# Sending the query maxima of an attention kernel by DMA: query by query in cross attention, as whole turned rows in self attention

## What was changed

In the long call, the turning matmuls, the PSUM place and ScalarE's copies are gone: SP sends, for each unit, eight transfers, each of 128 two-byte elements (one per partition of `nm`) into 128 neighbouring elements of one row of `qst`. In the short call the turning stays; ScalarE copies the turned rows with one instruction into a buffer `srow`, and one transfer sends both rows into `qst`. The first scores of a unit wait for `rows_in` instead of `shift_ready`. SP now issues loads two (long) or three (short) units ahead, between the rows. The step constants differ.

```diff
-            EARLY, TURN_AT, COPY_AT, TURN_O_AT = 4, 10, KT + 1, KT + 4
-            pv_at = [3, 3] + [t + 2 for t in range(2, KT)]
+            EARLY, TURN_AT, COPY_AT, TURN_O_AT = 5, 8, KT + 2, KT + 3
+            pv_at = [t + 3 for t in range(KT)]
         else:
             pairs = list(range(2))
-            EARLY, TURN_AT, COPY_AT, TURN_O_AT = 2, 0, 4, 5
+            EARLY, TURN_AT, COPY_AT, TURN_O_AT = 4, -1, 4, 6
...
-        order = [("row", 0)]
+        order = [] if long else [("row", u) for u in turn_first]
         for s in range(STEPS):
             order.append(("step", s))
-            if s in turn_at:
+            if s in turn_at and not long:
                 order.append(("row", turn_at[s]))
...
+        ROW_DMAS = 4 * QT if long else 1
+        LOADS_AHEAD = 2 if long else 3
...
             @block.sync
             def _(sp):
-                for u in range(UNITS):
+                def load(u):
...
+                def rows(u):
+                    if long:
+                        sp.wait_ge(max_done, u + 1)
+                        with nc.allow_non_contiguous_dma(reason="maxima of 128 queries a column, turned into a row"):
+                            for hh in range(2):
+                                for x in range(2 * QT):
+                                    sp.dma_start(qst[64 * hh:64 * hh + 1, u % RING, x // QT, (x % QT) * P:(x % QT + 1) * P],
+                                                 nm[:, u % 2, x, 64 * hh:64 * hh + 1]).then_inc(rows_in[u % 2], 16)
+                        return
+                    sp.wait_ge(shift_ready, u + 1)
+                    sp.dma_start(qst[0:65:64, u % RING, :, :].rearrange("p j n -> p (j n)"), srow[0:65:64, u % 2, :]).then_inc(rows_in[u % 2], 16)
+
+                for u in range(LOADS_AHEAD):
+                    load(u)
+                for u in range(UNITS):
+                    rows(u)
+                    if u + LOADS_AHEAD < UNITS:
+                        load(u + LOADS_AHEAD)
+                for h in range(2):
+                    sp.wait_ge(rows_in[h], ROW_DMAS * 16 * (UNITS // 2))
...
                     if t == 0:
-                        pe.wait_ge(shift_ready, 2 * u + 2)
+                        pe.wait_ge(rows_in[u % 2], ROW_DMAS * 16 * (u // 2 + 1))
...
-                    if s in turn_at:
+                    if s in turn_at and not long:
                         turn_max(turn_at[s])
...
                 def rows(u):
                     act.wait_ge(max_row, u + 1)
-                    r = u % RING
-                    for hh in range(2):
-                        act.activation(qst[64 * hh:64 * hh + 1, r, :, :].rearrange("p j n -> p (j n)"),
-                                       psum[64 * hh:64 * hh + 1, slot(("row", u)), :], ACT.Copy).then_inc(shift_ready, 1)
+                    wait(act, rows_in[u % 2], 16 * (u // 2))
+                    act.activation(srow[:, u % 2, :], psum[0:65, slot(("row", u)), :], ACT.Copy).then_inc(shift_ready, 1)
...
-                            wait(dve, max_row, u - 1)
+                            wait(dve, rows_in[u % 2], ROW_DMAS * 16 * (u // 2))
```

More of the change, by code:

```diff
@@ L201, in build_program @@
     rows_cleared = sem("rows_cleared")
+    rows_in = [sem("rows_in0"), sem("rows_in1")]
     with nc.Block() as block:
@@ L1059, in attention @@
     def attention(bufs, NK, k_dram, v, o_tok):
-        kst, qst, probs, mp, nm, oT, rec, zeros = bufs
+        kst, qst, probs, mp, nm, oT, rec, zeros, srow = bufs
         KTS = key_tiles(NK)
@@ L1095, in attention @@
                 pv_steps[KT * u + pv_at[t]].append((u, t))
-        turn_at = {KT * (u - 1) + TURN_AT: u for u in range(1, UNITS)}
+        turn_at = {KT * (u - 1) + TURN_AT: u for u in range(1, UNITS) if KT * (u - 1) + TURN_AT >= 0}
+        turn_first = [u for u in range(UNITS) if u not in turn_at.values()]
         copy_at = {KT * u + COPY_AT: u for u in range(UNITS)}
         turn_o_at = {KT * u + TURN_O_AT: u for u in range(UNITS)}
-        order = [("row", 0)]
+        order = [] if long else [("row", u) for u in turn_first]
         for s in range(STEPS):
             order.append(("step", s))
-            if s in turn_at:
+            if s in turn_at and not long:
                 order.append(("row", turn_at[s]))
@@ L1127, in wait_slot @@
                 if kind == "row":
-                    eng.wait_ge(shift_ready, 2 * (n + 1))
+                    eng.wait_ge(shift_ready, n + 1)
                 else:
@@ L1220, in _ @@
                 for u, g in max_first:
-                    if u == 1 and g == 0:
-                        turn_max(0)
+                    if g == 0 and u - 1 in turn_first and not long:
+                        turn_max(u - 1)
                     max_pair(u, g)
+                for u in turn_first if not long else ():
+                    if ("max", u + 1, 0) not in [("max", *x) for x in max_first]:
+                        turn_max(u)
                 for s in range(LAST + 1):
@@ L1249, in copy_o @@
                     act.activation(oT[:, u % 2, :], psum[:, AB, 0:S], ACT.Copy).then_inc(o_copied, 1)
-                rows(0)
+                for u in turn_first if not long else ():
+                    rows(u)
                 for s in range(LAST + 1):
@@ L1259, in _ @@
                                        ACT.Exp, scale=HD ** -0.5).then_inc(exp_done, 1)
-                    if s in turn_at:
-                        rows(turn_at[s])
                     if s in copy_at:
                         copy_o(copy_at[s])
+                    if s in turn_at and not long:
+                        rows(turn_at[s])
             @block.vector
@@ L1587, in build_program @@
     zeros = sb(st, "zeros", [65, 2 * S], BF16)
-    bufs = (kst, qst, probs, mp, nm, oT, rec, zeros)
+    srow = sb(st, "srow8", [65, 2, 2 * S], BF16)
+    bufs = (kst, qst, probs, mp, nm, oT, rec, zeros, srow)
     def operand_buffers(st, tag):
```

## The computation

```python
def _attn(q, k, v, mask):
    scores = jnp.einsum('bqhd,bkhd->bhqk', q, k) / np.float32(np.sqrt(HD))
    scores = jnp.where(mask[:, None, None, :], jnp.float32(-jnp.inf), scores)
    w = jax.nn.softmax(scores, axis=-1)
    return jnp.einsum('bhqk,bkhd->bqhd', w, v)
for i in range(NL):                       # NL = 6
    ...                                   # q, k, v of the normalised x, rotated
    x = x + _attn(q, k, v, src_mask).reshape(B, L, D) @ so_w[i].T
    ...                                   # k, v of the context, 1601 keys
    x = x + _attn(q, k, v, ctx_mask).reshape(B, L, D) @ co_w[i].T
    h = jax.nn.gelu(xn @ f1_w[i].T + f1_b[i], approximate=False)
    x = x + (h @ f2_w[i].T + f2_b[i])
```

## Baseline

| | |
|---|---|
| median of the runs | 4791.17 us |
| the profiled execution's own time | 4824.81 us |
| its span in the profile | 4822.9 us |
| PE, DVE, ACT, POOL busy | 77%, 64%, 54%, 15% of the span |
| PE matmuls | 3719.6 us, 33692 instructions |
| DVE | 3076.4 us, 6261 instructions |
| ACT | 2596.0 us, 3527 instructions |
| DMA queue q1 | 238410 packets, 231.48 MB, 19.5% of 16 engines |

### Its profile

The page is one execution under the profiler, slowest core; times in us unless marked ns, Lnnn a source line. Parts: engine busy times, 40 slices in busy tenths (PEclk is TensorE's granted clock), DMA queues, the critical chain, the costliest instruction groups (busy, mean ns, idle before and its releaser), DMA issues. The chain is left out here.

```text
span 4822.9 us, 87128 instructions
## 1 busy us (share of the span) xinstructions
PE 3719.6 (77%) x33692; PEld 1735.0 (36%) x33692; DVE 3076.4 (64%) x6261; ACT 2596.0 (54%) x3527; POOL 747.3 (15%) x736
## 2 busy tenths in 40 slices
PE   5999999958676886578765886758866788658879
PEld 2555555525432233322322223322233223232236
DVE  4666666651357974489555993569745895559931
ACT  3555555443244774367552773547734576527743
POOL 2433333410121001300013001110013000130000
PEclk9999999967787997889977997779978899779989
DMA  1000000012123212412114221242123221242201
GB/s 51 5 10 13 1 5 1 1 60 76 59 67 84 44 29 72 112 39 44 30 58 116 50 43 49 57 97 46 33 71 97 49 50 25 63 116 43 50 20 31
DMA packets 238821, 237.14 MB, mean 49 GB/s; under 512 B 23438, under 2 KB 209482, under 8 KB 237258
## 3 DMA queue, kind: packets, MB, share of 16 engines
q1 hardware_dynamic: 238410, 231.48, 19.5%
HBM read 137.55 MB, written 93.43 MB: 48 GB/s over the span
## 5 line engine op out<-in xcount | busy, mean ns | idle before, releaser
L1258 ACT ACTIVATE probs<-psum 128x1024 f32<-128x1024 f32 x1472 | 1468.7, 1024 | 547.9 <-PE psum L1194 537.5
L1273 DVE TENSOR_REDUCE mp<-psum 128x1 f32<-128x400 f32 (+1 forms) x3072 | 1602.8, 570 | 185.8 <-PE psum L1164 158.2
L1164 PE MATMUL psum<-kst,qst 57*128 57x400 bf16 (+1 forms) x3072 | 548.7, 352 | 376.3 <-DVE mp L1273 298.1
L1207 PE MATMUL psum<-probs,v_ctx 128*9 128x256 f32 (+1 forms) x9984 | 762.5, 385 | 1.5 <-ACT probs L1258 1.5
L1194 PE MATMUL psum<-qst,kst 57*128 57x256 bf16 (+1 forms) x5888 | 603.2, 285 | 54.4 <-ACT probs L1258 42.1
L798 DVE TENSOR_REDUCE mp<-psum 128x2 f32<-128x928 f32 (+1 forms) x256 | 287.5, 1123 | 303.9 <-PE psum L617 303.3
L311 POOL TENSOR_SCALAR rstd<-mv 128x2 f32<-128x2 f32 x84 | 18.8, 224 | 2927.9 <-DVE mv L337 2927.5
L1194 PEld LDWEIGHTS psum<-qst,kst 57*128 57x128 bf16 (+1 forms) x5888 | 181.8, 97 | 663.6 <-issue 417.7
L1242 ACT ACTIVATE qst<-psum 1x512 bf16<-1x512 f32 x416 | 241.4, 580 | 298.5 <-PE psum L1180 293.5
L1286 DVE TENSOR_REDUCE nm<-psum 128x2 bf16<-128x512 f32 x448 | 290.2, 693 | 169.9 <-PE psum L1171 167.3
L1164 PEld LDWEIGHTS psum<-kst,qst 57*128 57x128 bf16 x3072 | 153.3, 94 | 601.2 <-DVE mp L1273 463.2
(11 more groups left out here) (199 smaller groups left out, 4727.8 us busy)
## 6 DMA issues: line engine op xcount, KB each, us to landing
kst<-k_ctx_parts SPq DMA_DIRECT2D x192, 350.2 KB
qst<-q_parts SPq DMA_DIRECT2D x416, 56.0 KB
k_ctx_parts<-hi_layers SPq DMA_DIRECT2D x72, 300.0 KB, 4.5
k_ctx_parts<-mid_layers SPq DMA_DIRECT2D x72, 200.0 KB, 3.8
kst<-k_self_parts SPq DMA_DIRECT2D x192, 56.0 KB
q_parts<-hi_layers SPq DMA_DIRECT2D x24, 384.0 KB, 2.6
l_moe_w<-in_L_w SPq DMA_DIRECT2D x32, 256.0 KB, 2.7
W<-in_layers SPq DMA_DIRECT2D x7, 1155.0 KB
```

What stands on the lines that cost most here:

```text
L1164: mm = pe.matmul(psum[:, bank(n + hh), 0:cut[c + 1] - cut[c]], qst[rows, r, j, qt * P:(qt + 1) * P], kst[rows, r, j, cut[c]:cut[c + 1]], s ...
L1207: mm = pe.matmul(psum[VW * c:VW * c + VC, AB, 0:S], v[0:n, b, t, 4 * quad + c, :], probs[0:n, m % NP, (2 * hh + j) * S:(2 * hh + j + 1) * ...
L1258: act.activation(probs[0:n, s % NP, :], psum[0:n, slot(("step", s)):slot(("step", s)) + 2, :].rearrange("p a n -> p (a n)"), ACT.Exp, scal ...
L1273: dve.tensor_reduce(mp[:, u % 2, 2 * j + qt, hh, c:c + 1], psum[:, bank(n + hh), 0:cut[c + 1] - cut[c]], op=ALU.max, axis=AX.X).then_inc(m ...
```

## Timing with the edit

Slower: a run takes 14.2% more time than it did.

The changed kernel takes 5469.56 us (median of 4 runs, 5460.76 to 5486.24) against 4791.37 us before: a ratio of 1.142, 95% interval 1.139 to 1.145, slower by 678 us. Its profiled execution spans 5469.8 us, 646.9 us more than the one of before.

A forecast was written before the change was run, and what follows sets the result against it. VectorE was taken to bound cross attention, busy 85.55 of 92 us. Cross saving, cross starts, self saving and self starts gave 4791 - 48 + 18 - 34 + 21 = 4748 us; predicted 4750 us, between 4670 and 4885 us.

The forecast's parts named there:

- The step that failed: Cross attention's row transfers: eight issues near 4 us plus 2 us to the last landing, 6 us, so it just fits.
- the lead: Cross attention, ready maxima to the scores needing them: 5 us before the change, plus 1.4 us by starting one step sooner.
- The landing: Cross attention, after the eight row transfers are issued: an estimated 2 us until the last has landed.
- The other side: First scores of 96 cross units: late two-byte elements stall TensorE 1.5 us each, 144 us, about 4890 us; slower had chance 0.37.
- The starts: Starts of attention calls: 3 us lost at each, 18 us over six cross starts and 21 us over the self starts.
- The saving in cross attention: Cross units without turning matmuls and ScalarE's copies: 0.5 us saved in each of 96, 48 us.
- Self attention: Seven self calls, 112 units: one ScalarE copy fewer saves 0.3 us a unit, 34 us, less 21 us at starts.

## Afterwards

### Why the prediction was wrong

**The main cause.** In cross attention the eight transfers write 1024 single two-byte elements into the rows of two partitions of the query operand, and such writes are slow: the last landed 12.2 us after the first issue. With the same 1024 elements spread over 128 partitions, one in each for each transfer, it was 6.7 us and the kernel took 4731.61 us, not 5469.56; with whole rows of 16-byte pieces 6.7 us and 4715.4 us; with half of the elements 7.1 us and 4767.14 us. From the ready maxima to the first scores that need them, TensorE has work for some 6.5 us. What goes beyond this lead is a standstill of TensorE at the first scores of each unit, 5.8 us in the mean, and everything behind it in program order stands too.

**The step that failed.** The prediction reckoned eight issues near 4 us and 2 us more until the last has landed, 6 us in all, and concluded that it just fits. The issues took 5.0 us, 0.6 us each, a small miss, and the lead was rightly taken. The landing was the mistake: the last one came 7.2 us after the end of the issues, not 2. With whole rows it came 1.7 us after it (6.7 less 5.0), so the 2 us fit another form of transfer. The 2 us were taken as if these transfers were like any small one, and the only small transfer in the rows of before was one of whole 1 KB rows. Nothing there priced a transfer of single elements, and I should have held that term as unknown, with a wide range.

The Trainium skill, "DMA: Bandwidth & Descriptors", section "Rules for kernel authors", says that a last dimension that is not contiguous becomes one descriptor per element. The trace agrees: 111,000 more packets under 512 B, of which 96 x 1024 = 98,304 are two bytes long. Its section "Specifications" says that under 512 B the transfer engine does read-modify-write. By that alone the same 1024 two-byte writes should take as long when they are spread over 128 partitions as in the rows; they took 6.7 us against 12.2, so here the measurement decides: the place of the writes counts, and not only their size.

**The other side was seen, but too small.** The prediction named this very way to be slower, at 1.5 us a unit and 144 us. It was 7.7 us a unit (18.5 to 26.2): 5.8 us of standstill, and some 2 us more that go with TensorE's clock. The granted clock fell to 0.50 during the standstill and stayed there for the first work afterwards (eight products 1.04 us instead of 0.62); in the unit looked at, the first two steps (one key tile each) took 1.85 and 1.82 us instead of 1.05, which is 1.6 of these 2 us. That the clock makes up the rest is an inference. The Trainium skill, "TensorE: Matmul & The Clock Gate", section "Part 1: The HAM clock gate (the "warmup" mystery)", says that an idle TensorE goes back to 1.2 GHz; this trace agrees, with 0.97 and then 0.50 in the standstill. Computing the maxima three steps sooner showed how stubborn this part is: the standstill fell to 2.3 us a unit, but the kernel still took 5136.75 us.

**The starts.** The prediction gave 3 us for each of six cross starts; it was 6.7 us (32.9 to 39.6), the same slow landing, with hardly any work in front of it to hide it; with whole rows such a start took 34.0 us. For each self start it gave 3 us, and it was 4.0.

**The saving in cross attention was right.** The prediction said 0.5 us a unit for dropping the turning matmuls and ScalarE's copies. With whole rows sent in place of the elements a unit took 18.0 us against 18.5: the 0.5 us is there, and the slow landing, with the clock, took some 8 us back. Since the whole rows carried no maxima, this is the time such a transfer would leave, not a kernel that computes attention.

**Self attention was undersized.** The prediction gave 34 us of saving less 21 at the starts, 13 net. The calls became 82 us shorter, and with cross attention put back the kernel ran 77 us faster than the one before (ratio 0.984, 0.982 to 0.987). The saving was near 1 us a unit, not 0.3. It holds several edits together (one copy instead of two, the rows taken off the score path, the maxima four steps ahead instead of two); which of them brings how much was not tried.

**Contention was not it.** The next load stood right behind the row transfers and looked guilty in the trace. With it held back until the rows had landed the kernel took 5469.57 us; the six cross calls came to 2668.1 us together instead of 2703.4, 35 us of a loss of 751.5. It was the other way round: the rows held the load up (the packets of 3202 bytes took at most 1.1 us with the load held back, while 686 of them took over 3 us behind the rows).

**Sum.** In the profiled executions: cross +751.5, self -81.7, the rest -22.9, together +646.9 us. The untouched rest lay between 2238.0 and 2277.1 us in the traces of all eight kernels, so its 22.9 us are within what it varies by itself. What is open is whether the slow writes need to be neighbours within one transfer or only to share a partition. Eight neighbours in one partition were not slow when they came from eight transfers, one issue of 0.6 us apart; many scattered elements in one partition were not tried.

### What to carry to other kernels

Before a column is turned into a row by DMA, count the elements that are written singly into one partition: here 1024 of them, into two partitions, took 12 us, while the matmul with the identity that it replaced took four matmuls and two copies and cost the unit 0.5 us. A wait that an in-order TensorE meets at the head of each unit is paid in full, and again in granted clock, so a new producer there needs a measured landing time, not an estimate from transfers of another form. And take such a change apart: its self half alone, whole rows by one transfer, was a gain of 1.6%.

### What the runs showed of the hardware

- 1024 two-byte elements written into the rows of two partitions: 12.2 us from first issue to last landing; by estimate some 10 ns an element, as the first part of the first transfer landed at 1.7 us ((12.2 - 1.7) / 1024). The same elements spread over 128 partitions: 6.7 us, hardly more than the 5.0 us of the eight issues.
- The transfer engines' busy share does not show it: in the two stretches of 2 us with the rows under way (1624 to 1628) it is 0.12, and each two-byte packet is recorded with 9 ns (mean 8.6). The last of the unit's 1024 is recorded at 1628.5, the last landing at 1635.1. Only the landing tells.

```profile
1624.00:1626.00 2.00, 2.00 (x32) 0.66 (x28) 2.00 (x5) 1.51 (x2) 0.00 (x0) 1.00 0.12 0
1626.00:1628.00 2.00, 1.74 (x24) 0.56 (x20) 2.00 (x5) 1.95 (x3) 0.00 (x0) 1.00 0.12 0
```

- An element transfer holds SP 0.62 us (4.99 us for eight), a whole row of 256 B in 16 pieces just as long (4.96 us): the issue time does not tell the cheap form from the dear one.
- The transfers behind such rows are held up too: the five issues of the next load took SP 6.0 us (median of 84 units), against 2.2 us when they were held back until the rows had landed and 2.5 us behind whole rows. 686 of the load's 22,016 packets of 3202 bytes took over 3 us, up to 4.2 us; none took over 1.1 us in these other two forms. Here is the longest of the five issues in one unit, and the same issue of a unit with the load held back:

```profile
1629.78 3.58 SPq L1152 DMA_DIRECT2D qst<-q_parts  x1
```
```profile
1663.97 0.40 SPq L1152 DMA_DIRECT2D qst<-q_parts  x1
```
